# A gated mixer's grouped convolution: four taps in three rounded products each, against two taps per contraction in plain float32 on 64 columns

**Profile.** How to read it: one execution, slowest core, us unless ns; L and a number is a source line. 1 busy time by engine, 2 the same in 40 slices (tenths; PEclk the granted TensorE clock), 3 DMA queues, 4 the chain that set the end, 5 groups by cost and what they waited for, 6 DMA issues and landing times. The chain is left out here.

```text
span 2778.2 us, 45597 instructions
## 1 busy us (share of the span) xinstructions
PE 2366.8 (85%) x15266; PEld 1791.3 (64%) x15266; DVE 1525.3 (55%) x3440; ACT 1282.9 (46%) x2197; POOL 518.5 (19%) x429
## 2 busy tenths in 40 slices
PE   7999999999869999647888888888888877159997
PEld 6777777777658888525555555555555557149996
DVE  4544444444345454355666666666666646766664
ACT  2444444444445554624555555555555545024442
POOL 0111111111111111510110000100011013026663
PEclk8999999999989999768999999999999988569998
DMA  3200000000010000122333223223232207435542
GB/s 112 88 0 0 0 0 0 0 0 0 0 31 0 0 0 0 38 69 68 73 75 80 73 74 79 74 70 80 69 77 71 70 24 263 118 111 127 126 89 34
DMA packets 121392, 157.18 MB, mean 57 GB/s; under 512 B 24800, under 2 KB 102000, under 8 KB 121200
## 3 DMA queue, kind: packets, MB, share of 16 engines
q1 hardware_dynamic: 106992, 130.90, 17.2%
q0 software_dynamic: 14336, 25.44, 4.7%
HBM read 96.78 MB, written 58.98 MB: 56 GB/s over the span
## 5 line engine op out<-in xcount | busy, mean ns | idle before, releaser
L1461 DVE TENSOR_REDUCE at_top<-psum 128x1 f32<-128x512 f32 (+3 forms) x1024 | 447.2, 485 | 300.3 <-PE psum L1237 299.7
L1588 ACT ACTIVATE at_probs<-psum 128x512 f32<-128x512 f32 (+1 forms) x768 | 365.8, 530 | 346.5 <-PE psum L1255 344.5
L1235 PE MATMUL psum<-at_k_stack,at_q_stack 96*128 96x512 bf16 (+3 forms) x1024 | 295.4, 315 | 128.0 <-DMA at_k_stack<-qk_parts 72.5
L1253 PE MATMUL psum<-at_q_stack,at_k_stack 98*128 98x512 bf16 (+3 forms) x1024 | 288.9, 309 | 23.1 <-ACT at_probs L1588 16.8
L1235 PEld LDWEIGHTS psum<-at_k_stack,at_q_stack 96*128 96x128 bf16 x1024 | 103.1, 101 | 229.2 <-DVE at_top L1461 102.3
L1237 PE MATMUL psum<-at_mask_q,at_ident_b 128*128 128x128 bf16 x1024 | 206.3, 227 | 0.0
L1255 PE MATMUL psum<-at_mask_k,at_ident_b 128*128 128x128 bf16 x1024 | 202.4, 224 | 0.0
L1253 PEld LDWEIGHTS psum<-at_q_stack,at_k_stack 98*128 98x128 bf16 x1024 | 102.5, 100 | 115.1 <-issue 44.2
L1271 PE MATMUL psum<-at_probs,at_values 128*32 128x512 f32 (+3 forms) x2048 | 151.1, 436 | 0.9 <-ACT at_probs L1588 0.9
L570 POOL TENSOR_TENSOR y<-y,mean 128x512 f32<-128x512 f32 x64 | 83.2, 1333 | 364.8 <-ACT mean L623 364.8
L2312 POOL DMA_INDIRECT out<-ex_result,slot_tokens x64 | 119.6, 1869 | 102.8 <-DVE ex_result L2444 88.2
(11 more groups left out here) (404 smaller groups left out, 6142.1 us busy)
## 6 DMA issues: line engine op xcount, KB each, us to landing
qk_parts<-at_q_parts SPq DMA_DIRECT2D x96, 128.0 KB
qk_parts<-at_k_parts SPq DMA_DIRECT2D x96, 128.0 KB
at_q_stack<-qk_parts SPq DMA_DIRECT2D x64, 192.0 KB
at_k_stack<-qk_parts SPq DMA_DIRECT2D x64, 192.0 KB
x_residual<-in_x SPq DMA_DIRECT2D x16, 512.0 KB, 8.4
at_q_stack<-qk_parts SPq DMA_DIRECT2D x64, 128.0 KB
at_k_stack<-qk_parts SPq DMA_DIRECT2D x64, 128.0 KB
token_rows<-ro_h_tok SPq DMA_DIRECT2D x16, 512.0 KB, 3.0
```

Of the source, the lines that this page charges most:

```text
L1235: pe.matmul(out, q_stack[0:STACK, h, qt * P:(qt + 1) * P], k_stack[0:STACK, h, 0:w], start=True, stop=True)
L1253: pe.matmul(bank(bk)[:, col:col + w], k_stack[0:STACK + N_SHIFT, h, kt * P:(kt + 1) * P], q_stack[0:STACK + N_SHIFT, h, kt * P:T], start=T ...
L1461: dve.tensor_reduce(top[:, h, qt:qt + 1], bank(MAX0 + n % 2)[:, col:col + w], AX.X, ALU.max).then_inc(mxr.sem, 1)
L1588: act.activation(probs[:, slot(h), 512 * f:512 * f + w], bank(f)[:, 0:w], ACT.Exp).then_inc(ex.sem, 1)
```

**Starting point.**

| | before |
|---|---|
| time, median of 3 runs (lowest to highest) | 2779.84 us (2778.41 to 2786.03) |
| profiled execution: its time, its span | 2780.32 us, 2778.2 us |
| PE busy, whole span | 2366.8 us (85%) |
| DVE, ACT, POOL busy, whole span | 1525.3, 1282.9, 518.5 us |
| one batch of the mixer, 403.18 to 447.78: PE, DVE, ACT, POOL busy | 42.62, 20.97, 19.88, 6.16 us |
| granted TensorE clock in that batch, and over 30 to 750 us | 1.00, 0.99 |

**Task.**

```python
h = _layernorm(x, axis=-1) * (1 + ca) + sa
p = h @ in_proj_w.T
h, gate = (p[..., :I], p[..., I:])                     # I = 512
gate = silu(gate)
conv = conv_general_dilated(transpose(h), conv_w, padding=[(K - 1, 0)],
                            feature_group_count=G)     # K = 4, G = 8: 64 channels in, 64 out
h = transpose(conv + conv_b) * gate
residual = h
hn = _layernorm(h, ln_g, ln_b)
m = silu(hn @ fc_w.T + fc_b) @ cproj_w.T + cproj_b
h = m + residual
x = x + ga * (h @ out_w.T)
```

**Patch.** The convolution's input `h` is kept once, unsplit, in `h_st`: for each tile and each of its two groups g, one half of the partitions holds the group's 64 channels, and the other half holds the same channels shifted by one token. ScalarE writes the kept half of group 0 from PSUM, VectorE that of group 1; eight transfers per batch, issued by SyncE, write the shifted halves. A contraction over 128 partitions then covers two taps of one group, so a tile takes two plain float32 products for each of two groups, each on 64 columns, at column position 0 or 64. The convolution's weights come in by four transfers, without a split. VectorE takes two of the four subtractions `y - mean` over from GpSimd; the squares are taken in the order 2, 0, 3, 1. In TensorE's program the four-way variance product stands ahead of the first out product, not ahead of the third, and the product over `quads` ahead of the fourth, not the fifth. VectorE's `fc_lo` now stands ahead of the work on the next batch's h. The loads of x for batches 4 to 15 are issued one per batch, after the batch's shifts.

```diff
+HALF = P // 2
+SIDES = (slice(0, HALF), slice(HALF, P))
...
-        w_conv = pair("w_conv", [P, IK * TAPS, P])
+        w_conv = sb("w_conv", [P, 2 * IK * 2, HALF])
...
-        h_s = pair("h", [P, IK, TAPS - 1 + T])
+        h_st = sb("h_taps", [P, IK, 2, TAPS - 1 + T])
...
-            sp.dma_start(f_conv, t["conv_blocks"].rearrange("n p m -> p n m")).then_inc(conv_in, 16)
+            for g, side in enumerate(SIDES):
+                for rows, tap in ((SIDES[g], 1), (SIDES[1 - g], 0)):
+                    sp.dma_start(w_conv[rows, 2 * IK * g:2 * IK * (g + 1), :],
+                                 t["conv_blocks"][tap::2, side, side].rearrange("n p m -> p n m")).then_inc(small, 16)
...
-            sp.wait_ge(folded, 1)
-            sp.wait_ge(mod_done, 2)
-            sp.wait_ge(lo, len(PIECES))
-            for b in range(EARLY, NB):
-                load_x(b, x_rest.sem)
+            for i in range(NB):
+                for m in range(IK):
+                    for g in range(2):
+                        sp.wait_ge(*(ha, hd)[g](i, m + 1))
+                        sp.dma_start(h_st[SIDES[1 - g], m, g, TAPS:], h_st[SIDES[g], m, g, TAPS - 1:TAPS - 2 + T]
+                                     ).then_inc(hs[m].sem, 16)
+                b = i - 1 + EARLY
+                if EARLY <= b < NB:
+                    if b == EARLY:
+                        sp.wait_ge(folded, 1)
+                        sp.wait_ge(mod_done, 2)
+                        sp.wait_ge(lo, len(PIECES))
+                    else:
+                        sp.wait_ge(*x_rest(b - 1 - EARLY, 16))
+                    load_x(b, x_rest.sem)
...
-                    pe.wait_ge(*hl(i, 1))
+                    pe.wait_ge(*ha(i, 1))
+                    pe.wait_ge(*hd(i, 1))
...
-            pe.wait_ge(*hl(i, 4))
+            pe.wait_ge(*ha(i, 4))
+            pe.wait_ge(*hd(i, 4))
             if first:
-                pe.wait_ge(lo, CONV_W + 1)
+                pe.wait_ge(small, 13 * 16)
             for m in range(IK):
                 if m == 1 and not first:
                     pe.wait_ge(*vqs(i - 1, 1))
                 if m >= 2:
                     pe.wait_ge(*gs(i, m - 1))
-                for k in range(TAPS):
-                    last = product3(pe, bank(CONV + m), [w[:, m * TAPS + k, :] for w in w_conv],
-                                    [h[:, m, k:k + T] for h in h_s], k == 0, k == TAPS - 1)
+                pe.wait_ge(*hs[m](i, 32))
+                for k in range(2):
+                    for g, side in enumerate(SIDES):
+                        last = pe.matmul(bank(CONV + m)[side, :], w_conv[:, 2 * IK * g + 2 * m + k, :],
+                                         h_st[:, m, g, 1 + 2 * k:1 + 2 * k + T], start=(k == 0), stop=(k == 1),
+                                         tile_position=(0, HALF * g), skip_group_check=True)
...
 
             for m in range(DK):
                 for k in range(IK):
-                    if m == 0 and k == 2:
+                    if m == 0 and k == 0:
                         pe.wait_ge(*sq(i, 4))
                         for q in range(IK):
                             last = pe.matmul(bank(VQ)[32 * q:32 * q + 32, :], ones32[:, :], dev[:, q, :],
                                              start=True, stop=True, tile_position=(0, 32 * q))
                         last.then_inc(vqp.sem, 1)
-                    if m == 1 and k == 0:
+                    if m == 0 and k == 3:
                         pe.wait_ge(*vqs(i, 1))
                         pe.matmul(bank(VB), quads[:, :], quad_sum[:, :], start=True, stop=True).then_inc(vbp.sem, 1)
-                        if not last_batch:
-                            pe.wait_ge(*hTf(i + 1, 1))
+                    if m == 1 and k == 0 and not last_batch:
+                        pe.wait_ge(*hTf(i + 1, 1))
                     product3(pe, bank(OUT + m), [w[:, k, m * P:(m + 1) * P] for w in w_out],
                              [h[:, k, :] for h in y_s], k == 0, False)
             if not last_batch:
...
-        def dve_h_lo(dve, i, first):
+        def dve_keep_h(dve, i, first):
             for m in range(IK):
-                dve.wait_ge(*hh(i, m + 1))
-                dve.tensor_tensor(h_s[1][:, m, TAPS - 1:], bank(H0 + m), h_s[0][:, m, TAPS - 1:].bitcast(F32),
-                                  ALU.subtract).then_inc(hl.sem, 1)
+                dve.wait_ge(*hp(i, m + 1))
+                dve.tensor_copy(h_st[SIDES[1], m, 1, TAPS - 1:], bank(H0 + m)[SIDES[1], :]).then_inc(hd.sem, 1)
...
+                if not isinstance(i, int):
+                    dve.wait_ge(*x_rest(i + 1 - EARLY, 16))
+                    dve.nop(nofuse=True)
...
+            dve.wait_ge(*ms(i, 1))
+            for m in range(2, IK):
+                dve.tensor_tensor(dev[:, m, :], y[:, m, :], mean[:, :], ALU.subtract).then_inc(fc0.sem, 1)
...
                 dve.wait_ge(*iv(i, 1))
-                dve.wait_ge(*fc0(i, m + 1))
+                dve.wait_ge(*fc0(i, 2 + m + 1))
                 dve.tensor_tensor(fc[:, m, :], fc[:, m, :], inv[:, :], ALU.mult).then_inc(fc1.sem, 1)
-            if not last_batch:
-                dve_h_lo(dve, i + 1, False)
             for m in range(DK):
                 dve.wait_ge(*fh(i, m + 1))
                 dve.tensor_tensor(fc_s[1][:, m, :], fc[:, m, :], fc_s[0][:, m, :].bitcast(F32),
                                   ALU.subtract).then_inc(fl.sem, 1)
+            if not last_batch:
+                dve_keep_h(dve, i + 1, False)
...
         def pool_body(pool, i, last_batch):
             if not last_batch:
                 pool_rstd(pool, i + 1)
-            for m in range(IK):
+            for m in range(2):
                 if m == 0:
                     pool.wait_ge(*ms(i, 1))
                 pool.tensor_tensor(dev[:, m, :], y[:, m, :], mean[:, :], ALU.subtract).then_inc(dv.sem, 1)
...
-        def act_h_hi(act, i, first):
+        def act_keep_h(act, i, first):
             for m in range(IK):
                 if not first and m == 0:
                     act.wait_ge(*cp(i - 1, IK))
                 act.wait_ge(*hp(i, m + 1))
-                act.activation(h_s[0][:, m, TAPS - 1:], bank(H0 + m), ACT.Copy).then_inc(hh.sem, 1)
+                act.activation(h_st[SIDES[0], m, 0, TAPS - 1:], bank(H0 + m)[SIDES[0], :], ACT.Copy).then_inc(ha.sem, 1)
...
-            for m in range(IK):
-                act.wait_ge(*dv(i, m + 1))
+            for m, ready, n in ((2, fc0, 1), (0, dv, 1), (3, fc0, 2), (1, dv, 2)):
+                act.wait_ge(*ready(i, n))
                 act.activation(dev[:, m, :], dev[:, m, :], ACT.Square).then_inc(sq.sem, 1)
...
-                act_h_hi(act, i + 1, False)
+                act_keep_h(act, i + 1, False)
```

More of the change, by code:

```diff
@@ L162, in bank @@
             return ps[:, slot % 8, :]
-        pads, x_rest = signal("pads"), signal("x_loaded")
+        x_rest = signal("x_loaded", 16)
         s_stat, s_mom, s_eps = signal("stat", TT), signal("moments", TT), signal("eps")
@@ L167, in mixer_stage @@
         lnt, hTf, hTh, hTl = signal("ln_turned"), signal("hT_full", DK), signal("hT_hi", DK), signal("hT_lo", DK)
-        hp, hh, hl = signal("h_product", IK), signal("h_hi", IK), signal("h_lo", IK)
+        hp, ha, hd = signal("h_product", IK), signal("h_kept_low", IK), signal("h_kept_high", IK)
+        hs = [signal(f"h_shifted{m}", 2 * 16) for m in range(IK)]
         gp, gs = signal("gate_product", IK), signal("gate_silu", IK)
         cp, ys, yh, yl = signal("conv_product", IK), signal("y", IK), signal("y_hi", IK), signal("y_lo", IK)
-        mp, ms, dv, sq = signal("mean_product"), signal("mean"), signal("dev", IK), signal("square", IK)
+        mp, ms, sq = signal("mean_product"), signal("mean"), signal("square", IK)
+        dv = signal("dev_pool", 2)
         vqp, vqs, vbp, sd, iv = signal("quad_product"), signal("quad"), signal("var"), signal("std"), signal("inv")
-        fp, fc0, fc1 = signal("fc_product", DK), signal("fc_centred", DK), signal("fc_scaled", DK)
+        fp, fc0, fc1 = signal("fc_product", DK), signal("centred", 2 + DK), signal("fc_scaled", DK)
         fa, fh, fl = signal("fc_silu", DK), signal("fc_hi", DK), signal("fc_lo", DK)
@@ L184, in stage @@
             return spare[:, taken[0] - a * n:taken[0]].rearrange("p (a n) -> p a n", a=a)
-        f_in, f_conv = stage(DK, 2 * INNER), stage(IK * TAPS, P)
+        f_in = stage(DK, 2 * INNER)
         f_fc, f_fcg, f_out, f_cproj = (stage(IK, D) for _ in range(4))
@@ L197, in sem @@
             return ctx.enter_context(nc.semaphore("mw_" + name))
-        c_in, wmod_in, ident_in, x0_in, x_in = sem("c"), [sem("wmod_a"), sem("wmod_b")], sem("ident"), sem("x0"), sem("x")
-        w_in_in, conv_in, small = [sem("in_h"), sem("in_gate")], sem("conv"), sem("small")
+        c_in, wmod_in, x0_in, x_in = sem("c"), [sem("wmod_a"), sem("wmod_b")], sem("x0"), sem("x")
+        w_in_in, small = [sem("in_h"), sem("in_gate")], sem("small")
```

(52 more changed lines are left out.)

**Outcome.** The kernel now needs 3.2% less time.

| | before | after |
|---|---|---|
| time, median of 4 runs each, one more of the kernel before than above (lowest to highest) | 2781.24 us (2778.41 to 2786.03) | 2690.89 us (2688.49 to 2695.98) |
| ratio, 95% interval | | 0.9675 (0.9658 to 0.9692) |
| span of the profiled execution | 2778.2 us | 2689.3 us |
| one batch of the mixer | 44.60 us | 38.87 us |
| last turned output of the mixer starts at | 762.5 us | 672.0 us |

The kernel became 90 us faster. All of it is in the mixer: its last product starts 762.5 - 672.0 = 90.5 us sooner. Fifteen batches bring 15 x (44.60 - 38.87) = 86 us, and the stretch up to the first turned layer norm, with batch 0's convolution in it, 44.86 - 40.34 = 4.5 us. The clock has no part in it.

A forecast was written before the change was run, and what follows sets the result against it. The prediction took TensorE in the mixer as the bound: about 5.4 us saved per batch, 84 us over 15.5 batches, with about 0 to 2 us at the start; 2779.8 - 84 = 2696 us, range 2675 to 2722.

The forecast's parts named there:

- two products at once: In the mixer's convolution, two plain float32 products of 64 columns run side by side, a pair costing 0.93 to 1.06 us.
- that term: The mixer's convolution falls from 11.25 us to 7.5 to 8.5 us, saving 2.8 to 3.8 us per batch, likeliest 3.5.
- The wait for `fc_lo`: Ahead of the comb products TensorE's 1.70 us wait per batch should vanish.
- the first of the two reasons given: On VectorE fc_lo now stands ahead of the copies of h; before, it began only after 2.48 us of h_lo.
- The second reason: In TensorE's program the variance product comes about 1 us sooner, which helps remove the wait ahead of the comb products.
- The wait for the last square: TensorE's 0.28 us wait should vanish, as VectorE takes two of GpSimd's four deviations, although the four-way product comes 1.4 us earlier.
- The transfers: Loads of 128 KB each, starting when h is kept, some 9 us before the convolution needs them, land in time.
- The start: At the kernel's start the splitting of the convolution's weights falls away, saving about 0 to 2 us.
- The forecast's rival, no overlap: Convolution: 64-column products cost 0.93 us each, 14.9 us in all; 3.6 more per batch against 2 saved; about 2805 us; slower 0.07.

**Why the prediction was right, and where it was off.**

The forecast was 2696 us, 2675 to 2722; measured were 2690.89 us. It rested on a batch that gets shorter by 5.4 us; it got shorter by 5.73 us. Of the 90 us, the convolution gave 16 x 4.2 = 67, the wait ahead of the comb products 15 x 1.96 = 29, and a wait that grew took 15 x 0.46 = 7 back.

- **The main cause: two products at once.** The forecast took it that two plain float32 products on 64 columns each would run side by side, as four of 32 columns did in the kernel before (1.06 us for the four). They do. The changed kernel's convolution takes 7.03 us per batch in place of 11.25 us. With both groups put on the same columns it took 13.9 us and the whole kernel 2793.99 us (one run), more than before; so without the overlap there is no gain left. With the new convolution alone, all other moves undone, the kernel took 2704.36 us against 2785.52 of the kernel before, run beside it. The Trainium skill, TensorEngine Tiling (Array Packing), section Key Properties, says that different tiles of the array can load weights and multiply in parallel; the 13.9 against 7.03 us agree, a factor of 1.98 (13.9 / 7.03).
- **The size of that term was off.** The forecast priced a pair at 0.93 to 1.06 us, from four steps of the rounded form (0.234 us each) and from the one group of four; in a row a pair costs 0.88 us. The convolution saved 4.2 us per batch, not 3.5. The 1.06 us are the group's busy time, up to the end of its last record; the product behind it starts 0.99 us after the group (432.75 to 433.74 in the kernel before). Part of the rest is the way back to full width: from the last records on narrow columns to the first product of full width are 0.52 us, where the next pair comes after 0.43 us, and a row of pairs pays this once.
- **The wait for `fc_lo`** (the low part that the comb products need) **went, as forecast,** and for the first of the two reasons given: VectorE did 2.48 us of work on the next batch's h ahead of it. With `fc_lo` moved ahead and nothing else changed, the kernel before took 2752.71 us against 2784.81 for the unchanged one beside it, and a batch lost 1.96 us. With the work on h put ahead of `fc_lo` again in the changed kernel it took 2713.92 us and 0.70 us of the wait came back. Only part of it, since a copy of h needs no result of ScalarE, whereas `h_lo`, the low part of h in the kernel before, did. The second reason, that the variance product comes about 1 us sooner, did not hold: counted from the last fc product the product over `quads` starts 4.33 us later, not 4.59, so 0.26 us sooner. Nor was it needed: with the deviations on GpSimd and the variance products in their old places no wait appeared ahead of the comb products.
- **The wait for the last square did not go; here a step of the forecast failed.** It said that 0.28 us would vanish because VectorE takes two of GpSimd's four deviations. The wait grew to 0.74 us. VectorE and GpSimd subtract at the same time, and a deviation on VectorE took 1.78 us in place of the 0.685 us that it takes alone, while GpSimd's took 1.40 and 1.74 us. With all four on VectorE and GpSimd without deviations, four took 2.49 us, the wait was gone, and the kernel took 2677.8 us. With all four on GpSimd and the variance products back in their old places it took 2687.61 us. So this part of the change cost about 0.45 us per batch, some 7 us in all. The forecast gave the deviations beside each other no price at all; it took it that half of the work on each engine is done sooner. The trace of the kernel before already had rows in which a VectorE instruction with two inputs in SBUF, the memory on the chip, is stretched beside one of GpSimd (1.31 in place of 0.68 us, in the last section). The Trainium skill, SBUF — State Buffer, section SBUF: two separate sides, says that the two engines share a pair of ports that is "an exclusive lock, not a bandwidth split", also for a VectorE instruction with two inputs in SBUF against one of GpSimd that reads SBUF. The trace agrees: both start at about 415.5 us and are through at 419.14 us, 3.65 us, about as long as two after two would take one after the other (2.49 / 2 + 5.15 / 2 = 3.8 us, from four in a row on VectorE alone and four in a row on GpSimd in the kernel before). The four also end in turn, GpSimd's at 416.9 and 418.6 us, VectorE's about 0.55 us behind each, at 417.4 and 419.1 us.
- **The transfers stayed off the path, as forecast.** They land 2.3 us after issue, 128 KB each, and the last lands some 3 us before the convolution starts. The forecast had some 9 us for them and no term for their issue; SyncE takes 5.4 us to issue the eight, so of the 10.5 us between the first issue and the convolution about 3 are left.
- **The start** gave 4.5 us with batch 0, of which 4.2 is its convolution; the forecast counted half a batch and 0 to 2 us for it, about 3 to 5 us.
- The forecast's rival, no overlap, named about 2805 us; the experiment that forces it gave 2794 us.

Per batch, the forecast's terms were 3.5 for the convolution, 1.70 and 0.28 for the waits, 5.5 in all, which it rounded to 5.4. Measured were 4.2, 1.96 (what a batch lost by the order alone; the wait printed is 1.70) and -0.46, 5.7 in all. The convolution's missed 0.7 us and the square's missed 0.74 us cancel nearly. That is luck: the total was closer than its parts.

**What to carry to other kernels.**

Where a block-diagonal weight wastes half of the rows and columns, fill the rows with a shifted copy and put the two blocks side by side on 64 columns: a pair costs what one does, and plain float32 can then be cheaper than three rounded products on full width. Before work is split between VectorE and GpSimd, look whether VectorE's instruction would read two inputs from SBUF while GpSimd reads SBUF too; here such a helper was worse than none. And in an engine's program, put what the bottleneck waits for ahead of the work for the next batch: that one move, made by itself in the kernel before, was worth 32 us.

**What the runs showed of the hardware that was not expected.**

GpSimd's two deviations beside VectorE's stretched each of VectorE's from 0.685 to 1.78 us; all four on VectorE alone (2.49 us) were sooner done than two and two (3.65 us). GpSimd alone did four in 5.15 us (its timeline in the kernel before):

```profile
426.88 5.15 POOL L570 TENSOR_TENSOR y<-y,mean 128x512 f32<-128x512 f32 x4 [20.86 <-ACT mean L623]
```

It is not the tile `mean`, which both read, that does it. In the recurrence of the kernel before, which the change leaves alone, the two engines work on different tiles, and a product on VectorE takes 1.31 us beside GpSimd's, in place of 0.68 us without it. Beside it, it ends 0.55 us after GpSimd's has ended (timelines of the two engines):

```profile
911.88 1.30 POOL L885 TENSOR_TENSOR rc_gate_input<-rc_gate_input,rc_gate_new 128x512 f32<-128x512 f32 x1 [11.19 <-ACT rc_gate_new L929]
912.42 1.31 DVE L858 TENSOR_TENSOR rc_gate_forget<-rc_gate_forget,rc_c 128x512 f32<-128x512 f32 x1 [2.38 <-ACT rc_gate_forget L929]
...
915.39 0.68 DVE L858 TENSOR_TENSOR rc_gate_forget<-rc_gate_forget,rc_c 128x512 f32<-128x512 f32 x1
```

An instruction of VectorE (line 510) that reads `mean` from SBUF and its other tile from PSUM, where TensorE writes, is not stretched beside GpSimd's deviations: it takes 0.75 us in all 32 cases of the kernel before, and 0.73 us in the changed kernel, where all but one of them run without GpSimd.

One plain float32 product with 64 columns of weights and 512 moving columns costs 0.87 us alone and 0.88 us with a second beside it on the other 64 columns, while a rounded one at 128 columns costs 0.234 us; the plain one is thus a little cheaper than four rounded ones (0.94 us). Why, no run here shows.
